# Grouped attention: float32r terms in the two row halves of the array, and softmax sums inverted as 128 tokens x 16

## The edit

Four things change in the grouped attention. (1) q, k and the negated maxima are split into two float32r terms, and three products of terms are stacked: 48 rows of the contraction (50 with the maxima) in place of 96 (99). (2) The stack stands twice, at rows 0 and 64. Two heads that were computed one after the other are now issued as two matmuls on the two halves of the rows, into two PSUM banks. (3) The softmax sums are made as 128 tokens x 16 (4 tiles of tokens x 4 heads) in step 3 of the next group's loop, inverted there, and spread to 128 x 512 by 16 matmuls of 128 columns in step 5. (4) The projections are added straight to the activations, and the squares of the layer norm go through two small tiles.

```diff
-TERMS = [(0, 0), (0, 1), (1, 0), (1, 1), (0, 2), (2, 0)]
+TERMS = [(0, 0), (0, 1), (1, 0)]
 TERM_ROWS = HD2 * len(TERMS)
+ROWS = 64
...
-    k_st = sb("k_st", [TERM_ROWS + 3, KV2, S], BF16)
-    q_st = sb("q_st", [TERM_ROWS + 3, 2, 2 * G2, T], BF16)
+    k_st = sb("k_st", [ROWS + TERM_ROWS + 2, KV2, S], F32R)
+    q_st = sb("q_st", [ROWS + TERM_ROWS + 2, 2, 2, G2 // 2, T], F32R)
...
-            nc.tensor.matmul(take(base)[:], q_st[0:TERM_ROWS, g // 2 % 2, g % 2 * G2 + h, qt * P:(qt + 1) * P],
-                             k_st[0:TERM_ROWS, g, half * T:(half + 1) * T], start=True, stop=True).then_inc(dve_full, 1)
+            for j, bank in enumerate(take_two(base)):
+                rows = slice(j * ROWS, j * ROWS + TERM_ROWS)
+                nc.tensor.matmul(bank[:], q_st[rows, g // 2 % 2, g % 2, unit, qt * P:(qt + 1) * P],
+                                 k_st[rows, g, half * T:(half + 1) * T], start=True, stop=True).then_inc(dve_full, 1)
...
             for j in range(2):
-                h = g % 2 * G2 + 2 * unit + j
-                mm = nc.tensor.matmul(score[unit][:, j, :], k_st[:, g, kt * P:(kt + 1) * P], q_st[:, g // 2 % 2, h, :],
-                                      start=True, stop=not masked)
+                rows = slice(j * ROWS, j * ROWS + TERM_ROWS + 2)
+                mm = nc.tensor.matmul(score[unit][:, j, :], k_st[rows, g, kt * P:(kt + 1) * P],
+                                      q_st[rows, g // 2 % 2, g % 2, unit, :], start=True, stop=not masked)
...
-        def normalize(b, g, base):
+        def weight_sums(b, g, base):
 
             pe.wait_ge(raw_done, b * KV2 + g + 1)
-            nc.tensor.matmul(take(base)[:], weight_sum[:], raw[g % 2][:], start=True, stop=True).then_inc(dve_full, 1)
+            bank = take(base)
+            for qt in range(QT):
+                mm = nc.tensor.matmul(bank[:, qt * G2:(qt + 1) * G2], raw[g % 2][:, qt * P:(qt + 1) * P],
+                                      weight_sum[:, 0:P:32],
+                                      start=True, stop=True, skip_group_check=True)
+            mm.then_inc(dve_full, 1)
+
+        def spread(b, g, base):
+
+            pe.wait_ge(inv_done, b * KV2 + g + 1)
+            bank = take(base)
+            for qt in range(QT):
+                for h in range(G2):
+                    mm = nc.tensor.matmul(bank[32 * h:32 * h + 32, qt * P:(qt + 1) * P],
+                                          inv[:, qt, h:h + 1].broadcast_to([P, 32]), ident[:], start=True, stop=True,
+                                          skip_group_check=True)
+            mm.then_inc(dve_full, 1)
...
-            nc.vector.tensor_scalar(m_f[:], bank[0:G2 * QT, 0:P], -1.0, None, ALU.mult).then_inc(dve_free, 1)
+            nc.vector.tensor_scalar(m_part[:, 0], bank[0:G2 * QT, 0:P], -1.0, None, ALU.mult).then_inc(m_step, 1)
+            dve.wait_ge(m_step, n + 1)
+            nc.vector.scalar_tensor_tensor(out=m_part[:, 1], in0=bank[0:G2 * QT, 0:P], scalar=-1.0,
+                                           in1=m_part[:, 0].bitcast(F32), op0=ALU.mult, op1=ALU.subtract)\
+                .then_inc(dve_free, 1)
             freed(base)
-            split(m_part, m_f, m_step, m_split, n * 3)
+            dve.sem_inc(m_split, 1)
+
+        def invert(b, g, base):
+            wait(dve, att_done, b * KV2 + g)
+            nc.vector.reciprocal(inv[:].rearrange("p q h -> p (q h)"), full(base)[:, 0:QT * G2]).then_inc(dve_free, 1)
+            freed(base)
+            dve.sem_inc(inv_done, 1)
 
         def normalize(b, g, base):
-            wait(dve, att_done, b * KV2 + g)
-            nc.vector.reciprocal(inv[:], full(base)[:]).then_inc(dve_free, 1)
+            nc.vector.tensor_tensor(att[g % 4][:], raw[g % 2][:], full(base)[:], ALU.mult).then_inc(dve_free, 1)
             freed(base)
-            nc.vector.tensor_tensor(att[g % 4][:], raw[g % 2][:], inv[:], ALU.mult).then_inc(att_done, 1)
+            dve.sem_inc(att_done, 1)
...
-            if g == KV2 - 1:
-                nc.vector.tensor_tensor(x[:, b], x[:, b], u1[:], ALU.add).then_inc(added, 1)
```

More of the change, by code:

```diff
@@ L17 @@
 ACT = mybir.ActivationFunctionType
-F32, BF16, F16 = mybir.dt.float32, mybir.dt.bfloat16, mybir.dt.float16
+F32, F32R, BF16, F16 = mybir.dt.float32, mybir.dt.float32r, mybir.dt.bfloat16, mybir.dt.float16
 U8, I32 = mybir.dt.uint8, mybir.dt.int32
@@ L1655, in grouped_attention @@
     maskT = sb("maskT", [P, KT, T])
-    kf, qf = sb("kf", [P, S]), sb("qf", [P, T])
-    k_part, q_part = sb("k_part", [P, 3, S], BF16), sb("q_part", [P, 3, T], BF16)
-    k_st = sb("k_st", [TERM_ROWS + 3, KV2, S], BF16)
-    q_st = sb("q_st", [TERM_ROWS + 3, 2, 2 * G2, T], BF16)
+    raw_q = ExitStack()
+    qf = raw_q.enter_context(nc.sbuf_tensor("gq_qf", [P, T], F32))
+    raw_q.close()
+    q_lo = sb("q_lo", [P, T], F32R)
+    q_hi = sb("q_hi", [P, T], F32R)
+    k_part = sb("k_part", [P, 2, T], F32R)
+    k_st = sb("k_st", [ROWS + TERM_ROWS + 2, KV2, S], F32R)
+    q_st = sb("q_st", [ROWS + TERM_ROWS + 2, 2, 2, G2 // 2, T], F32R)
     v_st = sb("v_st", [P, KT, KV2, 32])
@@ L1685, in grouped_attention @@
     v_done, combined, mask_used = (sem(n) for n in ("v_done", "combined", "mask_used"))
-    pv_done, raw_done, att_done, added = (sem(n) for n in ("pv_done", "raw_done", "att_done", "added"))
+    pv_done, raw_done, inv_done, att_done, added = (
+        sem(n) for n in ("pv_done", "raw_done", "inv_done", "att_done", "added"))
     passed = sem("passed")
-    squared, var_in, std_done, rstd_done, normed, finished = (
-        sem(n) for n in ("squared", "var_in", "std_done", "rstd_done", "normed", "finished"))
+    squared, sq_free, var_in, std_done, rstd_done, normed, finished = (
+        sem(n) for n in ("squared", "sq_free", "var_in", "std_done", "rstd_done", "normed", "finished"))
     SCALE = float(1.0 / np.sqrt(np.float32(HD2)))
@@ L1693, in grouped_attention @@
     UNITS = 2 * KT
-    CLEARS = 4
+    CLEARS = 5
+    STACKS = 2 * len(TERMS)
     LOADS, LATE = 5, 4
@@ L1699, in grouped_attention @@
     EARLY = KV2 - 2
-    FIRST = (2 + 2 + MAXES + 1) + START * (MAXES + 1) + 2 + (START - 1) + 2
-    PER = KV2 * (1 + MAXES + 1) + 2 + 2 + KV2 // 2 * (1 + FT) + 2
+    SUM_AT, SPREAD_AT = 3, 5
+    FIRST = (2 + 2 + MAXES + 1) + START * (MAXES + 1) + 2 + 2 * (START - 1) + 2
+    PER = KV2 * (2 + MAXES + 1) + 2 + 2 + KV2 // 2 * (1 + FT) + 2
     def group(b, g):
@@ L1742, in _, with flat @@
             sp.dma_start(dst[:], hbm[src]).then_inc(loaded_late, 16)
+        def flat(name, n):
+            return scratch[name].rearrange("p i s -> p (i s)")[:, 0:2 * n].bitcast(F32)
+        k_parts = [flat("k", S), flat("k2", S)]
+        q_parts = [flat("q", T), flat("q2", T)]
         def stack_rows(b, heads, done):
             for t, (_, i) in enumerate(TERMS):
-                src = scratch["k"].rearrange("(h p) i s -> i p h s", p=HD2)[i]
-                sp.dma_start(k_st[t * HD2:(t + 1) * HD2, heads, :], src[:, heads, :]).then_inc(done, 16)
+                src = k_parts[i].rearrange("(h p) s -> p h s", p=HD2)
+                for at in (0, ROWS):
+                    sp.dma_start(k_st[at + t * HD2:at + (t + 1) * HD2, heads, :].bitcast(F32), src[:, heads, :]).then_inc(done, 16)
         def stack_keys(b):
[L1751 to L1754, removed]
+            wait(sp, k_last, b * 16 * STACKS)
+            for half in range(2):
+                sp.wait_ge(k_split, 2 * b + half + 1)
+                for i in range(2):
+                    sp.dma_start(k_parts[i][:, half * T:(half + 1) * T], k_part[:, i].bitcast(F32)).then_inc(k_out, 16)
+            sp.wait_ge(k_out, (b + 1) * 64)
             stack_rows(b, slice(0, EARLY), k_stacked)
@@ L1763, in stack_queries @@
             sp.wait_ge(q_split, n + 1)
-            wait(sp, q_stacked, n * 16 * len(TERMS))
-            sp.dma_start(scratch["q"], q_part[:]).then_inc(q_out, 16)
-            sp.wait_ge(q_out, n * 16 + 16)
+            wait(sp, q_stacked, n * 16 * STACKS)
+            for i, part in enumerate((q_hi, q_lo)):
+                sp.dma_start(q_parts[i], part[:].bitcast(F32)).then_inc(q_out, 16)
+            sp.wait_ge(q_out, n * 32 + 32)
             for t, (i, _) in enumerate(TERMS):
-                src = scratch["q"].rearrange("(h p) i s -> i p h s", p=HD2)[i]
-                sp.dma_start(q_st[t * HD2:(t + 1) * HD2, g // 2 % 2, :, :], src).then_inc(q_stacked, 16)
+                src = q_parts[i].rearrange("(u j p) s -> j p u s", p=HD2, j=2)
+                for j in range(2):
+                    at = j * ROWS + t * HD2
+                    sp.dma_start(q_st[at:at + HD2, g // 2 % 2].rearrange("p g u t -> p (g u) t").bitcast(F32), src[j])\
+                        .then_inc(q_stacked, 16)
         def stack_max(b, g):
             sp.wait_ge(m_split, b * KV2 + g + 1)
-            for i in range(3):
-                sp.dma_start(q_st[TERM_ROWS + i:TERM_ROWS + i + 1, g // 2 % 2, g % 2 * G2:(g % 2 + 1) * G2, :],
```

(99 more changed lines are left out.)

31 lines of the change are left out of this document (15 added, 16 removed).

## What the kernel has to compute

```python
q = hidden_state @ Wq + bq;  k = encoder_hidden_state @ Wk + bk;  v = encoder_hidden_state @ Wv + bv
q = q.reshape(b, l, KVH, GROUPS, HD).transpose(0, 2, 3, 1, 4)      # KVH 8, GROUPS 4, HD 16
k = k.reshape(b, s, KVH, HD).transpose(0, 2, 1, 3);  v = v.reshape(b, s, KVH, HD).transpose(0, 2, 1, 3)
scores = jnp.einsum('bkgld,bksd->bkgls', q, k) * scale
scores = scores + encoder_attention_mask[:, :, None, :, :]
attn = jax.nn.softmax(scores, axis=-1)
out = jnp.einsum('bkgls,bksd->bkgld', attn, v)
x = out.transpose(0, 3, 1, 2, 4).reshape(b, l, H) @ Wo + bo + hidden_state
mu = jnp.mean(x, axis=-1, keepdims=True);  var = jnp.var(x, axis=-1, keepdims=True)
return (x - mu) * jax.lax.rsqrt(var + EPS) * gamma + beta
```

## The kernel as it stood

| | before |
|---|---|
| time, median of 3 (us) | 5050.94 (5043.23 to 5055.0) |
| profiled execution: time, span (us) | 5044.21, 5042.3 |
| TensorE matmul busy over the span | 4155.0 us (82%) |
| VectorE busy over the span | 3278.6 us (65%) |
| ScalarE busy over the span | 1442.8 us (29%) |
| scores of the grouped attention, first to last start | 2706.1 to 3829.5 us |
| 2940 to 3040 us: TensorE, VectorE, ScalarE busy | 92.59, 76.15, 46.94 us |

### Its profile

How to read it: one execution, slowest core, us unless ns; L and a number is a source line. 1 busy time by engine, 2 the same in 40 slices (tenths; PEclk the granted TensorE clock), 3 DMA queues, 4 the chain that set the end, 5 groups by cost and what they waited for, 6 DMA issues and landing times. The chain is left out here.

```text
span 5042.3 us, 49345 instructions
## 1 busy us (share of the span) xinstructions
PE 4155.0 (82%) x14432; PEld 1575.2 (31%) x14498; DVE 3278.6 (65%) x4134; ACT 1442.8 (29%) x2072; POOL 1600.9 (32%) x1057
## 2 busy tenths in 40 slices
PE   6898999699987777776886998998986877777679
PEld 2333334244432222222332232332322222222234
DVE  5767666311117888888335877877885688888933
ACT  1323333211102222222212544444443212222212
POOL 1656656400005545454010010101000554545501
PEclk8999999899989899898997999999998989999889
DMA  3111111200010000000022131212201000000000
GB/s 122 49 41 56 33 54 43 85 17 17 17 68 22 15 23 15 15 15 15 26 80 40 37 72 37 60 23 63 46 10 68 22 15 15 15 22 15 15 35 25
DMA packets 75658, 184.13 MB, mean 37 GB/s; under 512 B 13328, under 2 KB 46864, under 8 KB 70416
## 3 DMA queue, kind: packets, MB, share of 16 engines
q1 hardware_dynamic: 71376, 156.00, 10.6%
q0 software_dynamic: 4032, 25.17, 1.4%
HBM read 140.76 MB, written 39.85 MB: 36 GB/s over the span
## 5 line engine op out<-in xcount | busy, mean ns | idle before, releaser
L2123 DVE TENSOR_REDUCE gq_mx<-gq_dve_bank 128x1 f32<-128x512 f32 x1024 | 639.9, 684 | 156.5 <-PE gq_dve_bank L1923 149.6
L2278 ACT ACTIVATE gq_probs<-gq_score 128x1024 f32<-128x1024 f32 x512 | 497.1, 1021 | 549.4 <-PE gq_score L1941 540.0
L1439 POOL TENSOR_TENSOR at_total<-at_total,at_probs 128x1024 f32<-128x1024 f32 x192 | 449.7, 2378 | 68.8 <-ACT at_probs L1399 68.8
L663 POOL TENSOR_TENSOR L1tm_states<-L1tm_states,L1tm_r 128x512 f32<-128x512 f32 x256 | 332.6, 1302 | 324.9 <-DVE L1tm_states L397 323.9
L663 POOL TENSOR_TENSOR L3tm_states<-L3tm_states,L3tm_r 128x512 f32<-128x512 f32 x256 | 332.6, 1302 | 323.9 <-DVE L3tm_states L397 322.9
L1399 ACT ACTIVATE at_probs<-at_score 128x1024 f32<-128x1024 f32 x256 | 250.9, 1022 | 589.7 <-PE at_score L1111 539.6
L1923 PE MATMUL gq_dve_bank<-gq_k_st,gq_q_st 96*128 96x512 bf16 x1024 | 366.1, 397 | 52.7 <-DMA gq_q_st<-q_parts 25.9
L1280 DVE TENSOR_REDUCE at_mx<-at_dve_bank 128x1 f32<-128x512 f32 x512 | 316.6, 683 | 46.8 <-PE at_dve_bank L1094 44.8
L1941 PE MATMUL gq_score<-gq_q_st,gq_k_st 99*128 99x512 bf16 x1024 | 313.5, 388 | 34.0 <-DMA gq_q_st<-gq_m_part 18.8
L397 DVE TENSOR_TENSOR_SCAN L1tm_states<-L1tm_w,L1tm_states,L1tm_kv_bank 128x512 f32<-128x512 f32 x256 | 325.0, 1270 | 4.0 <-ACT L1tm_w L568 3.9
L397 DVE TENSOR_TENSOR_SCAN L3tm_states<-L3tm_w,L3tm_states,L3tm_kv_bank 128x512 f32<-128x512 f32 x256 | 324.9, 1270 | 4.0 <-ACT L3tm_w L568 3.9
(11 more groups left out here) (355 smaller groups left out, 6886.0 us busy)
## 6 DMA issues: line engine op xcount, KB each, us to landing
at_k_st<-k_parts SPq DMA_DIRECT2D x48, 256.0 KB, 4.4
gq_q_st<-q_parts SPq DMA_DIRECT2D x96, 128.0 KB, 5.0
at_ctxT<-context SPq DMA_DIRECT2D x4, 2048.0 KB, 7.3
k_parts<-at_k_part SPq DMA_DIRECT2D x16, 512.0 KB, 2.6
ml_mask_b<-L_mask SPq DMA_DIRECT2D x4, 2048.0 KB, 7.2
L1tm_v_st<-v_parts SPq DMA_DIRECT2D x16, 512.0 KB, 3.5
gq_ctxT<-context POOLq DMA_DIRECT2D x4, 2048.0 KB, 11.6
gq_mask<-L_mask POOLq DMA_DIRECT2D x16, 512.0 KB, 8.8
```

The source lines that it names most:

```text
L663: nc.gpsimd.tensor_tensor(at, at, r[:, ft % 2], ALU.mult).then_inc(rs_done, 1)
L1439: nc.gpsimd.tensor_tensor(heads, probs[unit][:] if kt == 1 else heads, probs[i % 4][:], ALU.add)\
L2123: nc.vector.tensor_reduce(mx[:, h, qt, half:half + 1], full(base)[:], AX_X, ALU.max).then_inc(dve_free, 1)
L2278: nc.scalar.activation(probs[i % 4][:], score[unit][:], ACT.Exp).then_inc(score_free, 1)
```

## Forecast, written ahead of the run

TensorE was taken to pace the group's loop at 2.84 us a step, VectorE at about 2.5 us after the change. Loop 87 plus group's end 96 minus 42 us gave 141 us saved: 4910 us, range 4860 to 5000.

## On the chip

Change in run time: +1.7%.

The changed kernel took 5131.07 us in the median (5121.73 to 5142.81) against 5047.08 us before; the ratio is 1.0166 (95% interval 1.0137 to 1.0195). It is 84 us slower.

The account below looks back on a forecast made before the run.

Parts of the forecast that it names:

- bubbles because a pair needs two of three banks, about 10 us: In the grouped attention's loop: waits for two of three banks by each pair of matmuls, a loss of about 10 us.
- VectorE then paces the step at about 2.5 us: In the grouped attention's loop: VectorE sets the pace, 0.34 us less per step over 8 steps and 32 groups, 87 us.
- TensorE's part of a step: In the grouped attention's loop: paired matmuls cut TensorE's share from about 2.6 to about 1.8 us, given one-pass float32r and overlapping halves.
- The group's end: Between two groups' loops: without the long reciprocal, scores start about 4 us earlier with projections, perhaps 2 us otherwise; 96 us.
- The sums inside the loop: Sums, inversion, spread and multiplication return inside the loop: about 1 us of VectorE per group, a loss of 32 us.
- the outcome "slower": Whole kernel: the change makes it slower, chance 0.09; faster by over 0.2% had 0.88, within 0.2% had 0.03.
- a two-pass float32r or halves in series: Loop matmuls: both failing adds 1.7 us per step, 440 us, near 5390 us; only one failing, near 4990 us.

## Afterwards

### Why the prediction was wrong

The forecast was 4910 us, 141 us faster; the kernel took 5131 us, 84 us slower.

**Main cause: pairs in a ring of three banks.** The maxima's matmuls, formerly issued one bank at a time and spread over the step, now go in twos, each behind a wait for two of the three banks. When a pair is let go, at most one bank is still to be read. With the two of the pair that gives VectorE 1.8 us of work (reductions of 0.64 us each, one of them already begun), but with the other scores and the values between them the next pair starts only 1.65 us later, and its result reaches VectorE 0.54 us after that: VectorE idles 0.36 us. In the other half of the step TensorE idles 0.54 us for VectorE. With one bank at a time and everything else as changed the kernel took 5074.5 us, 57 us less, and the step fell from 2.94 to 2.70 us. With the pairs alone put into the kernel before, in bfloat16, that kernel went from 5049.3 to 5111.4 us and its step from 2.84 to 3.14 us. What still parts the kernel with one bank at a time from the kernel before, 27 us, is sought in the items below, of which the sums measured 16 us and the key stack 24 us. The failed step is "bubbles because a pair needs two of three banks, about 10 us": it was 57 to 62 us. With it fell "VectorE then paces the step at about 2.5 us", worth 87 us in the forecast: no engine paced it, each waited for the other. Whether the wait for two banks or the bunched order weighs more stays open, as both runs changed the two together. The Trainium skill, page "TensorEngine Tiling (Array Packing)", "Gotcha 1: PSUM Pressure", says that different row tiles write to different PSUM banks. This kernel is written so, and the two matmuls of a pair, which the trace shows starting within 0.01 us of each other, fill their two banks together.

**TensorE's part of a step: right in kind, off in size.** Forecast: from 2.6 to 1.8 us, if float32r streams in one pass and the halves overlap. Both held. But before the change TensorE's part was the whole 2.84 us, since the values hold it 1.0 us and not 0.9, and afterwards it is about 2.2 us: the values, and pairs of 0.24 us where the weights are loaded ahead but 0.34 us where a pair starts together with the load of its weights, as each does that has waited for banks. That load takes 0.20 us in the mean, against 0.10 us in bfloat16. The same page of the Trainium skill, "PSUM Bottleneck", says that tiling speeds up TensorE but not the emptying of PSUM. The trace agrees: the reductions take 2.57 us a step (2.48 us before), so the matmul time that the halves save could not have brought the step below about 2.5 us.

**The group's end: mis-sized.** The forecast gave 4 us to ends with projections and 2 us to the others. With projections it was 1.3 us (from 9.0 to 7.7 us between the combination of the maxima and the next scores), and with queries nothing (5.2 and 5.3 us). The reciprocal of 3.34 us lay beside the projections, whose 16 instructions take 7.1 us of TensorE, and TensorE idled only 0.28 us for it; the other 1.0 us is the matmul of the sums that left the end. At 11 such ends that is some 14 us in all, not 96 us; the ends that also stack keys did not get shorter (11.0 to 12.3 us before, 12.1 to 14.4 after). I read the start of the second half of the projections as the end of a wait, though the first half had filled it.

**The sums inside the loop: right in kind, small in size.** Forecast about 32 us, as VectorE's time; each of the two steps that hold them became 0.6 us longer (2.94 to 3.54), 1.2 us a group or 37 us, and in each TensorE gives them 1.06 or 1.08 us. With sums and inversion put back at the end, the changed kernel took 5112.7 us (overlapping intervals), and with one bank at a time as well 5058.9 us against 5074.5. The part as a whole, inside the loop against at the end, is no gain. Both runs point to a loss of 16 to 18 us, but neither settles it.

**Left out of the forecast: the key stack.** Two copies of half as many rows in 4 bytes double its bytes, and the 4 KB transfers of the maxima queue behind them: at the end of the group that stacks the next batch's keys TensorE idled 4.4 us, and in all it waited 36.6 us for these transfers (18.8 us before). With the second copy not refilled after the first batch, the kernel with one bank at a time went from 5074.5 to 5050.4 us, 24 us less. That kernel computes with stale keys, so this is a price and no remedy.

**Left out: the clock.** In the profiled execution TensorE was at 1.2 GHz for about 212 us of the 31 groups, 73 us before; some two thirds of it followed idle stretches of 4 to 7 us, the rest shorter ones. A step at that level takes 4.6 us, so the 139 us more are worth up to about 50 us (139 x (1 - 2.94 / 4.6)), an estimate that overlaps with the items above, since the idle stretches come from them. It isn't the main cause: the pairs cost 62 us in the kernel before with only 88 us at half clock, and the kernel with one bank at a time and the sums put back had 220 us at half clock and took 72 us less than the changed one. Over whole executions the granted clock was 0.910 to 0.916 in the changed kernel and 0.913 to 0.917 with one bank at a time, so the clock can hold only a part of the 57 us between them. Doubling the query projection to fill idle time didn't help (5181.7 us). Why the kernels with float32r in half the rows spent 145 to 262 us at half clock wasn't isolated and stays open. So does the start of the stage: the first group's maxima are combined 19 us later in the span, 3 us of which lie ahead of the stage. The edits of projections and layer norm weren't undone alone. The forecast had the outcome "slower" only by way of a two-pass float32r or halves in series; neither happened, and the wait of the pairs, which did make it slower, stood in it at 10 us.

### What to carry to other kernels

Two matmuls that run together also need their banks together: before pairing them, follow the ring through one step and count what the consumer has left to read while the producer does its longest other job (here the scores and values between two pairs against 0.64 us a bank). An engine made faster can bring nothing if its outputs arrive in larger lumps: here the pairs' matmul time fell and the step grew from 2.84 to 2.94 us. A long instruction at a group's end is worth only what the other engine idles for it (0.28 us here, not 3.34), and a doubled stack is to be priced by the small transfer queued behind it (24 us here).

### What the runs showed of the hardware

- Two float32r matmuls of 48 rows and 512 columns in the two row halves start within 0.01 us of each other (the six in 2912.4 to 2916.5 us last 0.50 us each, and each pair together 0.50 us). At full clock the next pair starts 0.24 us after them where their weights were loaded ahead, and 0.34 us where they start together with that load; two bfloat16 matmuls of 96 rows took 0.44 us.
- Loading 128 columns of weights took 200 ns in the mean with float32r in 48 rows and 98 ns with bfloat16 in 96 rows.
- A wait of 4.36 us for a DMA was followed by some 24 us at half clock (46.8 us at a granted clock of 0.74). From 2990 to 3004 us, at a granted clock of 0.50, TensorE was busy 12.93 of 14.00 us.
- The same loop, one bank at a time and sums at the end, had 220 us at half clock with float32r in half the rows, against 73 us with bfloat16 in 96 to 99 rows. The key stack had also doubled, and with float32r, one bank at a time and the sums in the loop it was 156 us, so the type and the rows are not shown to be the reason.
